# Casting the hidden activations of an expert mixture in pairs of chunks

### Which function is being tuned?

```python
# first mixture (L0_ffn): E = 8, H = 256
h = gelu(einsum('nd,edh->enh', xf, W1) + b1[:, None, :], approximate=False)
o = einsum('enh,ehd->end', h, W2) + b2[:, None, :]
y = einsum('ne,end->nd', comb, o)
# second mixture (L1_ffn): E = 8, FF = 512
hid = gelu(einsum('bnd,edf->bnef', y, W1) + b1)
eo = einsum('bnef,efd->bned', hid, W2) + b2
out = einsum('bned,bne->bnd', eo, gate)
```

### What does the change do?

VectorE's `hidden` does nothing for an even chunk. For an odd one it waits for that chunk's activation and casts the even and the odd chunk in one operation of 128 x 1008, and its semaphore goes up by 2. All order strings are new but SyncE's for the end; each holds the same number of pieces of every letter, except that TensorE's start has 195 w's in place of 197.

```diff
-SP_ROUND = ("llallqqoqq")
+SP_ROUND = ("alllloqqqq")
...
-POOL_ROUND = ("llhhhhlhhhahhhhaaaaaahaaahhhahaaaaaahhhhhahlhhhhhhhlhlhhhqhhhhhhhhhhhhhhh")
+POOL_ROUND = ("llhhhhlhhhhhhhaahaaaaahaaaahhhaaaaaahhhhhahlhhhhhhlhlhhhhqhhhhhhhhhhhhhhh")
...
-ACT_ROUND = ("hhhlhlhllhhlhlhhhlhhllhhalaaaaaaalaahaaalhhaaaahallahhllhhahhhlalhhhllhllahhhahhqhlhqhhqhlllllql"
-             "hlqlhlhhllhhlhh")
+ACT_ROUND = ("hhhhlhlllhhlhhhlhlhlhlhhaaaalaaaahlaaaalahaaaahalhlahhllhhhahhlahlhhllhllahhhahhqhhlqhhqhlllllql"
+             "hlhlqlhhllhhlhh")
...
-DVE_ROUND = ("lalhahaaohlhaahllllallhaahoaaahaahaahhaaaalolhlhhlllhlllhllllhahllolhlalahqlahalaholllhhhhoalhhh"
-             "ahoalahoalhhoqqhhhlollqohlllholhhoqhhlhqlolhqlhohhlho")
+DVE_ROUND = ("llhaahahholaaallhlllhlaaahaohaaahahahahaaaalhhlohlllllhhllllollallllhahlahlhaalaholhllhhhoalhhha"
+             "hhqoalahohlahoqqlhhollhhlqolhlolhohhqhlqhlolhlohqhhol")
...
-PE_ROUND = ("hhaoohoaohhlaohllhaolohhlaohlhaolaoaohhaaaolahlhalllooallaaalllhallhaallloollhhallaaaloaloahlalh"
-            "lahllloohlhohohooahlohaohllhlloohhoohoohahaoohqlhlohohloqhohloqohlqlollolhlohloqlhoholhhloo")
+PE_ROUND = ("hhaohohaoholhaollaoohlhlhlaohhaolaohaohhaaalhalohallalolalaalloolllhaallalollhaallaaloalhahhlalo"
+            "lhallloolhhoohhaoohhloaohllhlloohhooohohaahoohqllhoohhloqhlohqhoolqlollolhlholoqlhoohlhhloo")
...
@@ -1281,8 +1281,10 @@
             def hidden(kind, p, c):
 
                 _, before = chunks_before(kind, p)
-                dve.wait_ge(F["hid_ready"], n(before + c + 1))
-                nc.vector.tensor_copy(hid_hi[:, c % 8], hid[:, c % HIDS]).then_inc(F["hid_hi_done"], 1)
+                if c % 2 == 1:
+                    dve.wait_ge(F["hid_ready"], n(before + c + 1))
+                    two, four = (c - 1) % 8, (c - 1) % HIDS
+                    nc.vector.tensor_copy(hid_hi[:, two:two + 2], hid[:, four:four + 2]).then_inc(F["hid_hi_done"], 2)
 
             def output(kind, p, j):
```

More of the change, by code:

```diff
@@ L175 @@
 SPREAD0, SPREAD1 = 6 * 16, 9 * 16
-SP_START = ("aqqqqqqqqlalllqqqq")
-SP_ROUND = ("llallqqoqq")
+SP_START = ("qqqqaqqqqallllqqqq")
+SP_ROUND = ("alllloqqqq")
 SP_END = ("lllloo")
-POOL_START = ("qaaaaaaaaaaaaaaaaaahhhhhhhhqhhhhhhhhlllaaaaaaaaaaaaaaaaaahhhlhhhhhlhlqhhhhhhhhhhh")
-POOL_ROUND = ("llhhhhlhhhahhhhaaaaaahaaahhhahaaaaaahhhhhahlhhhhhhhlhlhhhqhhhhhhhhhhhhhhh")
-POOL_END = ("llhhhlhhhhhhhhhhhhhlhhhhhlhlhhhhhhhhhhhhhhhhhhhhhhhhhhhhhhhhhhhhhh")
-ACT_START = ("qqqqqaaaaaaaaaaaaaaaaaaaaaahhhhahhqhhhhhhqhqhqqhhllllllaaaalaalaalaaaaaalaaalaalaalalhlhhlhahhhl"
-             "hlhqllllhhhhqlqhllllllhlhlqllqlhhhlh")
@@ L186 @@
-ACT_ROUND = ("hhhlhlhllhhlhlhhhlhhllhhalaaaaaaalaahaaalhhaaaahallahhllhhahhhlalhhhllhllahhhahhqhlhqhhqhlllllql"
-             "hlqlhlhhllhhlhh")
-ACT_END = ("hhlhlllhlhhlhhhhlhhlllhlhhllhlhllhhlhlhhhllllhhhlhlllllllllhlhhlhhhlhhhhhhhhhhhhhhhhhhhhhhhhhhh")
-DVE_START = ("qqqqqqqaaaaaaaaaaaaaaaaaaaaaaaaaaqaaaahhhhaohhqoqhhohhhohhqohqqohhoqolalaaaaaaaalaaallllalaaalaa"
-             "aalllalllllallalaallaqlllalaalalhlhhlllhahholhohqhlohqhlolhlllllolqhohhlqhlqlolhohhqhl")
-DVE_ROUND = ("lalhahaaohlhaahllllallhaahoaaahaahaahhaaaalolhlhhlllhlllhllllhahllolhlalahqlahalaholllhhhhoalhhh"
-             "ahoalahoalhhoqqhhhlollqohlllholhhoqhhlhqlolhqlhohhlho")
@@ L193 @@
[L193 to L199, removed]
@@ L200 @@
-PE_ROUND = ("hhaoohoaohhlaohllhaolohhlaohlhaolaoaohhaaaolahlhalllooallaaalllhallhaallloollhhallaaaloaloahlalh"
-            "lahllloohlhohohooahlohaohllhlloohhoohoohahaoohqlhlohohloqhohloqohlqlollolhlohloqlhoholhhloo")
-PE_END = ("hohoohlolloolhhlhlhohlohhohhohlllllhllolllollohlllolllllolohllhllllhlohhholoohhlllloohhoooohhlll"
-          "olollhllllolohhloohhohhlolhohohhohohoohhohohoohhohohohhohhohooohhoohoohhhoooohoooo")
+POOL_START = ("qaaaaaaaaaaaaaaaaaahhhhhhqhhhhhhhhhhalllaaaaaaaaaaaaaaaaahhlhhhhhlhlqhhhhhhhhhhhh")
@@ new lines @@
+POOL_ROUND = ("llhhhhlhhhhhhhaahaaaaahaaaahhhaaaaaahhhhhahlhhhhhhlhlhhhhqhhhhhhhhhhhhhhh")
+POOL_END = ("lllhhhhhhhhhhhhhhhhhlhhhhhllhhhhhhhhhhhhhhhhhhhhhhhhhhhhhhhhhhhhhh")
+ACT_START = ("qqqqqaaaaaaaaaaaaaaaaaaaaaahhhahqhhhhhhqhhqhhqqhhllllllaaaaallaaalaaaaaalaaaalalaallalhhlahhhhll"
+             "hhllllhhhhqqlhlllllqlhllhlhqlqlhhhhl")
+ACT_ROUND = ("hhhhlhlllhhlhhhlhlhlhlhhaaaalaaaahlaaaalahaaaahalhlahhllhhhahhlahlhhllhllahhhahhqhhlqhhqhlllllql"
+             "hlhlqlhhllhhlhh")
+ACT_END = ("hhlhlllhlhhhlhllhllhhhlhlhhhllhlhlhhllhhhllllhhhlhlllllllllhlhhlhhhhlhhhhhhhhhhhhhhhhhhhhhhhhhh")
@@ new lines @@
+DVE_START = ("qqqqqqqaaaaaaaaaaaaaaaaaaaaaaaaaaqaaaahhhahhqohhoqhhhohohhqohhqqohoqolalaaaaaaaalaaalallllaaalaa"
+             "aalllalllllallalaallalllalqhalalalhlhllhhaohlhhohloqqhlholhlllllholhqholhqlqlhlohhqhol")
+DVE_ROUND = ("llhaahahholaaallhlllhlaaahaohaaahahahahaaaalhhlohlllllhhllllollallllhahlahlhaalaholhllhhhoalhhha"
+             "hhqoalahohlahoqqlhhollhhlqolhlolhohhqhlqhlolhlohqhhol")
+DVE_END = ("hllhlllhllllohhhohhlhllllhlhlhlhlllohhlllhlllllholhhlllhhlholohlhlllllhllhhollhhlholhhhhlhhhohhh"
+           "ohhhhohhhhhohhhhohhhhohhhoo")
@@ new lines @@
+PE_START = ("qwwwwwwwwwwwwwwwwwqwwwwwqqqwwwwwwwwwwwwwwwwwwwwwwwwwawwawwwawwwawwwawwwawwwawwwawwwwaaawawwwwwaw"
+            "wawawwwaawwawwaawwwwwaawwaawwwwwwwawwwawwwawwwwwawwwwwwwwwwwwwwwwwawwwwwahhwwwwwhhawahhqoohhoohh"
+            "oohhoqohhooqqoohhooqooawwwwawwwwawwwawlawwallawwwwwalwwwwwwwwwwaalaalwwalawawwwaawwlawlaalllaall"
+            "aalllallawwwallalllwwwwllwwwlawwlwawlhlllhllhwwawlhhhooahlhqohllllhohhoohoohlllqloohllollollhqlq"
+            "qloohhlhhool")
+PE_ROUND = ("hhaohohaoholhaollaoohlhlhlaohhaolaohaohhaaalhalohallalolalaalloolllhaallalollhaallaaloalhahhlalo"
+            "lhallloolhhoohhaoohhloaohllhlloohhooohohaahoohqllhoohhloqhlohqhoolqlollolhlholoqlhoohlhhloo")
@@ L206, in chunks_of @@
+PE_END = ("hohoohlhhllhlollooohohlhohlhlolllllhhlllollholllhllholllolhololllhllhloohhhoolhllllhohohoohlllol"
+          "ooollllllholohhloohhohholhhloohhhoohohohhohohoohhohohoohhohhooohhohohoohhohooooooo")
 def chunks_of(kind, p):
```

### What did one profiled run look like?

How to read it: one execution, slowest core, us unless ns; L and a number is a source line. 1 busy time by engine, 2 the same in 40 slices (tenths; PEclk the granted TensorE clock), 3 DMA queues, 4 the chain that set the end, 5 groups by cost and what they waited for, 6 DMA issues and landing times.

```text
span 4115.3 us, 104222 instructions
## 1 busy us (share of the span) xinstructions
PE 3969.7 (96%) x40901; PEld 2888.2 (70%) x40901; DVE 3329.8 (81%) x9263; ACT 2840.7 (69%) x4857; POOL 2549.7 (62%) x2496
## 2 busy tenths in 40 slices
PE   9889999999999999999999999999999999999988
PEld 4457677777767777777777777777777777777766
DVE  4478888888888888888888888888888888888866
ACT  4347777777777777777777677777767777777744
POOL 2246666666666666666666666666666666666646
PEclk9999999999999999999999999999999999999989
DMA  6111110001111010111101011110001111001100
GB/s 183 46 29 29 32 32 27 22 17 32 32 32 32 20 28 17 32 32 32 32 17 30 18 32 32 32 32 17 22 27 32 32 32 31 17 19 29 30 16 6
DMA packets 137273, 127.63 MB, mean 31 GB/s; under 512 B 29008, under 2 KB 135568, under 8 KB 136784
## 3 DMA queue, kind: packets, MB, share of 16 engines
q1 hardware_dynamic: 136784, 120.97, 10.2%
HBM read 71.12 MB, written 49.55 MB: 29 GB/s over the span
## 4 chain that ended last, share of the span: by engine, by line
PE 70%; DVE 20%; DMA 3%; SPq 2%; issue 2%; ACT 2%; POOL 1%; DVEq 0%; ACTq 0%
PE pf L1315 12%; PE pf L1317 11%; PE pf L1316 11%; PE pa L1568 9%; DVE h L1299 4%; PE pa L1460 3%; PE pa L1361 3%; DVE hid_hi L1285 3%; PE pa L1315 3%; PE pa L1317 3%; PE pa L1316 3%; PE pa L1549 3%; PE pa L1446 3%; DVE row_max L1247 2%; SPq L510 2%
## 5 line engine op out<-in xcount | busy, mean ns | idle before, releaser
L701 POOL TENSOR_TENSOR hid_lo<-hid,hid_hi 128x504 f16<-128x504 f32 x1536 | 1789.2, 1179 | 889.5 <-DVE hid_hi L1285 888.6
L897 ACT ACTIVATE hid<-pf,vec 128x504 f32<-128x504 f32 x1536 | 1025.2, 678 | 505.8 <-PE pf L1317 454.1
L1315 PE MATMUL pf<-w_hi,hid_hi 128*126 128x128 f16 x6144 | 1147.2, 225 | 42.4 <-DVE h L1299 38.3
L1317 PE MATMUL pf<-w_hi,hid_lo 128*126 128x128 f16 x6144 | 1121.9, 221 | 0.0
L1316 PE MATMUL pf<-w_lo,hid_hi 128*126 128x128 f16 x6144 | 1121.5, 221 | 0.0
L1315 PEld LDWEIGHTS pf<-w_hi,hid_hi 128*126 128x126 f16 x6144 | 843.5, 137 | 197.8 <-DVE h L1299 106.1
L1285 DVE CAST hid_hi<-hid 128x504 f16<-128x504 f32 x1536 | 799.1, 540 | 87.4 <-ACT hid L897 87.0
L1316 PEld LDWEIGHTS pf<-w_lo,hid_hi 128*126 128x126 f16 x6144 | 845.4, 138 | 30.3
L1317 PEld LDWEIGHTS pf<-w_hi,hid_lo 128*126 128x126 f16 x6144 | 847.4, 138 | 0.0
L1299 DVE SCALAR_TENSOR_TENSOR h<-pf,gates,h 126x128 f32<-126x128 f32 x2048 | 572.8, 342 | 52.7 <-PE pf L1317 52.5
L665 POOL TENSOR_TENSOR pt<-pt,band 126x262 f32<-126x262 f32 x512 | 358.6, 716 | 373.0 <-ACT pt L803 372.9
(11 more groups left out here) (215 smaller groups left out, 7431.0 us busy)
## 6 DMA issues: line engine op xcount, KB each, us to landing
qk_spread<-terms SPq DMA_DIRECT2D x224, 126.0 KB, 2.6
qk_spread<-terms SPq DMA_DIRECT2D x192, 63.0 KB, 2.3
y_scratch<-hid SPq DMA_DIRECT2D x32, 252.0 KB, 2.1
y_in<-y_scratch SPq DMA_DIRECT2D x32, 252.0 KB, 3.2
terms<-qk_hi SPq DMA_DIRECT2D x32, 252.0 KB, 2.3
terms<-qk_lo SPq DMA_DIRECT2D x32, 252.0 KB, 2.4
qk_spread<-terms SPq DMA_DIRECT2D x32, 252.0 KB
terms<-ot_hi SPq DMA_DIRECT2D x32, 252.0 KB, 2.4
```

Of the source, the lines that this page charges most:

```text
L701: nc.gpsimd.tensor_tensor(hid_lo[:, c % 8], hid[:, c % HIDS], hid_hi[:, c % 8], ALU.subtract).then_inc(hid_lo_done[c % 2], 1)
L897: nc.scalar.activation(hid[:, c % HIDS], pf[:, c % 2, 0:TOK], func, bias=vec[:, bias:bias + 1]).then_inc(F["hid_ready"], 1)
L1315: nc.tensor.matmul(out, ah, bh, start=start, stop=False, skip_group_check=skip)
L1317: return nc.tensor.matmul(out, al, bh, start=False, stop=stop, skip_group_check=skip)
```

### How fast was the old version?

| | |
|---|---|
| time, median of 3 runs | 4110.01 us (4109.32 to 4114.44) |
| the profiled execution, its own time | 4117.0 us |
| its span | 4115.3 us, mean granted clock 0.994 |
| TensorE matmuls (PE) busy | 3969.7 us, 96% |
| VectorE (DVE) busy | 3329.8 us, 81% |
| ScalarE (ACT) busy | 2840.7 us, 69% |
| GpSimd (POOL) busy | 2549.7 us, 62% |
| chain that ended last | PE 70%, DVE 20%, DMA 3% |
| casts (line 1285) | 1536, 799.1 us busy |
| low parts (line 701, GpSimd) | 1536, 1789.2 us busy |
| gated sums (line 1299) | 2048, 572.8 us busy |

### What was expected?

TensorE was taken to bound the rounds. Shorter waits for VectorE, 20 us in 3000 us and 4 in the rest, with nothing charged for the pairs' lateness, gave 4086 us, between 4050 and 4124.

### What happened to the run time?

Slower: a run takes 0.72% more time than it did.

The kernel after takes 4138.97 us (median of 4 runs, 4136.2 to 4141.23) beside 4109.66 us for the kernel before on the same chip: a ratio of 1.0072, with a 95% interval from 1.0057 to 1.0087. It is slower by 29 us. The profiled execution has a span of 4134.5 us at a mean granted clock of 0.996 (before 0.994). Of the kernel with `z` moved clear (experiment 5) one of ten runs took 7757.05 us, and no ratio uses it.

The account below looks back on a forecast made before the run.

Parts of the forecast that it names:

- The bound: In the rounds TensorE, busy 1172.80 of 1200 us, sets the time; VectorE changes can win at most roughly 85 us.
- The sizes of the casts: On VectorE, a pair takes 672 ns in place of 832; with fewer hold-ups, 214 of 3330 us go.
- the new orders have room to hide this: Pairs' first chunks cast some 2.5 us later and GpSimd's two subtractions at once were to cost nothing.
- The row given for it: Profile row cited for the pairs' lateness: ScalarE already waited 32.6 us for low parts through the four hidden buffers.
- the sum: Gain counted from TensorE's shorter waits for VectorE: 20 us in the 3000, and 4 in the rest.
- the way to a slower kernel that the prediction named: Bursts delay ScalarE and TensorE's up-projections some 0.7 us a round, or late pair casts: about 4130 us; slower, chance 0.23.
- the one from VectorE's time to TensorE's waits: From about 6% less VectorE time, a third of TensorE's 59.8 us of waits counted as won: 20 us in 3000.
- the three waits: TensorE's waits in 3000 us: gated sum 28.2, gate terms 21.5, scaled probabilities 10.1 us; a third was to go.
- the forecast gain: TensorE waits less for VectorE: 20 us in 3000 us and 4 in the rest of the kernel.

Follow-up runs that it names:

- experiment 5: The kernel after, with only `z` moved ahead by some 24 us in VectorE's order for a round: 4119.18 us, ratio 1.0022 to the kernel before.

### Why was the prediction wrong?

**The main cause.** The pairs came with new orders for every engine, and in the new kernel TensorE waits in places where it hardly did before. Lateness is here the time by which a matmul starts later after the one before it than the fastest such pairs do, where that is over 60 ns. It grew by 0.76 us a round for low parts ahead of projections, by 0.62 for normed inputs and by 0.37 for hidden chunks, and fell by 0.36 for scores. With the smaller ones this is 1.02 us a round, 31 us in 30 rounds, where the kernel lost 29. The gain that was to pay for it stayed away. TensorE's lateness for gated sums and gate terms was 2.42 us a round before and is 2.36 after, because the new order of VectorE puts the scaling `z` of the next input beside GpSimd's squares (one operation of 126 x 1024) and ahead of the gated sum. `z` takes 2242 ns there in place of 536, in 29 of 32 rounds.

**How far this is shown.** With `z` alone moved some 24 us ahead in VectorE's order the kernel takes 4119.2 us in place of 4139.0, and the lateness for gated sums and gate terms is 1.68 us a round. So `z`'s place is worth 20 us, shown by taking it away, and with `z` clear the new kernel is better than the kernel before by 0.74 us a round (22 us) at these waits. At all other waits it is worse by 1.06 us a round (32 us), and what is left of the loss is 9 us. These other waits are read from the traces; no run takes them away. Moving `z` to the same place in the kernel before, with its single casts, makes that one slower by 17 us. A hold-up beside the squares is not new in itself: in the kernel before a cast meets them in 18 of 32 rounds and a step of the gate softmax in 12. How much of the 20 us is `z`'s hold-up and how much its own half microsecond isn't separated.

**The bound was right.** TensorE is what limits the rounds, its work stays the same, and what moves is its waiting. The whole loss, 0.94 us a round in 30 rounds, is more waiting at the same clock.

**The sizes of the casts were right.** A pair was estimated at 672 ns, and its median is 675. The casts were to fall by 214 us in all, and fell from 799.1 to 594.0, by 205. With the orders and waits of the new kernel but two operations in place of one, the time is 4233.0 us and VectorE busy 137 us longer: the merging itself is worth 94 us there.

**The step that failed first: "the new orders have room to hide this".** The prediction looked for the price of the pairs in their lateness and in ScalarE's buffers, said that the new orders would hide it, and put it at nothing. The row given for it pointed at the wrong place. ScalarE's wait for low parts did grow as feared, from 32.6 to 163.1 us in 3000, but with six buffers in place of four that wait vanished and the time was 4144.9 us, no better. Nor does the profile show TensorE waiting for a late cast. The price was TensorE's new waits, 31 us, and no term of the sum stood for them. So the way to a slower kernel that the prediction named isn't what happened, and that its 4130 us was near is luck.

**The second step that failed is the one from VectorE's time to TensorE's waits.** The prediction said that VectorE would do 6% less and that a third of TensorE's 59.8 us of waits for it would go in 3000 us, 24 us in the whole kernel. VectorE is busy for only 93 us less (2.8%), with `z` taking 49 us more (29 x 1.7). By the names of the profile the three waits fell from 59.8 to 43.7 us, close to the forecast. But 10.1 of this are the probabilities, where TensorE is late for nearly as long as before (0.50 us a round after 0.54) and the profile now names ScalarE for it. At gated sums and gate terms the lateness fell by 0.06 us a round, 2 us in all. The saving is spread over 24 casts a round, while these waits sit in one chain of some 7 us, which holds no cast, only one ahead of it: gated sum, gate softmax, top two, gate terms. `z` came into that chain. Without it the forecast gain was about there, 22 us.

**What stays open.** Whether the pairs force the new waits or the orders chose them. Two of them exchanged away by order, with `z` clear, gave 4157.8 us in place of 4119.2, as the waits moved on to the next operations and ScalarE needed one more table load of 1283 ns a round.

### What carries over to other kernels?

Where engines work by fixed orders, less work on an engine off the critical path is worth what it shortens in the chains that the limiting engine waits for: find them first and see if the operation is in one. When a change brings new orders, these are a change of their own, with a price of their own (31 us of new waits here). Compare all waits of the limiting engine before and after, not only the ones that you meant to shorten. Look in the trace, too, for operations whose duration in this place is far from their usual one; here one scaling that met a long GpSimd operation, and stood ahead of what TensorE waits for, cost 20 us. Moving it past the next operation of the chain gained nothing (4174.1 us in place of 4139.0); moving it out of the chain did (4119.2).

### What did the runs show of the hardware that was not expected?

- Which of the two engines is held up isn't read from the records' starts. In the kernel after, the scaling `z` starts 0.07 us before GpSimd's squares in the records and is the one that waits until they end. In 12 rounds of the kernel before, a cast starts 0.01 us after the squares and runs in some 410 ns, and the squares take up to 2172 ns in place of 1892. The Trainium skill says in "SBUF — State Buffer", section "Who interferes with whom", that whoever issues first gets the ports for the whole instruction; GpSimd's spans are rough, and the records of no run here settle it.
- With the new orders it is `z` that is held up beside the squares in nearly every round (29 of 32). With the old order and `z` put there it is `z` in 13 of 32 rounds, and in 17 the cast just ahead of it.
- With the gated sum put ahead of `z`, TensorE stood idle for 1.70 us in one piece in each round and then, after one short matmul, for another 0.35 us. A stretch of 3.4 us at the 1.2 GHz level followed in nearly every round, at a cost of 0.97 us a round. The Trainium skill, in "TensorE: Matmul & The Clock Gate", section "What's actually happening", has 1.2 GHz as the level of an idle or cold array; that TensorE's idle time stands ahead of each fall agrees with it.
- The length of the idle piece alone doesn't decide this. In the old order with `z` beside the squares TensorE stood idle for up to 1.80 us in one piece, once a round, and the clock's records show no fall from 320 to 3990 us. The kernel after, with pieces of up to 1.20 us, has none there either.
